# Regrouping the start of an attention and expert layer: token chunks fetched first, normalising spread over four engines

## The edit

- All four token chunks are fetched ahead of the first key and query weights.
- The roots' refinement of each chunk moves from VectorE to GpSimd (the last chunk's stays on VectorE). Tiles are normalised by GpSimd, VectorE or ScalarE by a table: the last chunk by VectorE alone.
- The high and low parts of the values are made by GpSimd in four chunks. The low parts of the turned tokens are no longer staged and subtracted: the low parts of the values are turned by TensorE and copied by ScalarE, two chunks before step 0 and two in steps 0 and 1.
- silu of the conditioning is an exponential with three small VectorE operations, so one function table serves the start of ScalarE.
- The core's own tokens are turned first; 8 units, not 9, run before step 0; the low query part of group 1 is taken in step 1; what `LATER` lists for steps 1 to 5 comes one step later; TensorE does 26 matmuls whose result nobody reads, in gaps of the start.

```diff
-START_UNITS = UNITS_H + 1
-UNITS_BY_STEP = [3] + [4] * 5 + [3] * 2 + [2] * (STEPS - 8)
+START_UNITS = UNITS_H
+UNITS_BY_STEP = [4] * 6 + [3] * 2 + [2] * (STEPS - 8)
...
-NORM_BY = [["dve", "pool", "pool", "pool"]] * (KEY_CHUNKS - 1) + [["dve", "dve", "pool", "pool"]]
+NORM_BY = [["pool", "pool", "pool", "dve"], ["dve", "dve", "act", "act"], ["dve", "dve", "dve", "act"], ["dve"] * 4]
...
+IDLE_BANK, IDLE_WORK = START_FILLS["z3"], (11, 4, 7, 4)
...
             rows_in(0)
             sp.dma_start(silu_c[:, 0:1], C).then_inc(c_in, 16)
             sp.dma_start(wmod[:, 0:2 * P], WMOD[:, 0:2 * P]).then_inc(wmod_in[0], 16)
-            wk_pairs(0)
             rows_in(1)
-            wq_pairs(0)
             rows_in(2)
             rows_in(3)
+            wk_pairs(0)
+            wq_pairs(0)
+            sp.dma_start(wmod[:, 2 * P:6 * P], WMOD[:, 2 * P:6 * P]).then_inc(wmod_in[1], 16)
             wk_pairs(1)
             wq_pairs(1)
-            sp.dma_start(wmod[:, 2 * P:6 * P], WMOD[:, 2 * P:6 * P]).then_inc(wmod_in[1], 16)
             wk_pairs(2)
...
-            for t in norm_tiles["pool"]:
-                pool.wait_ge(shift_ok, t // 4 + 1)
-                pool.tensor_scalar(z_aug[:, t, 1:P], x[:, t, 1:P], rstd[:, t:t + 1], shift[:, t:t + 1], ALU.mult, ALU.add
-                                   ).then_inc(normed["pool"], 1)
-            for n in range(KEY_CHUNKS):
-                cols = slice(BANK * n, BANK * (n + 1))
-                pool.wait_ge(staged, n + 1)
-                pool.tensor_tensor(zt_low[:, cols], staging(n), zt_high[:, cols].bitcast(F32), ALU.subtract
-                                   ).then_inc(zt_low_ok, 1)
-            pool.wait_ge(zv_high_ok, 1)
-            pool.tensor_tensor(zv_low[:, :, :], z_aug[:, :, :], zv_high[:, :, :].bitcast(F32), ALU.subtract
-                               ).then_inc(zv_low_ok, 1)
+            def chunk_root(n):
+                tiles = slice(4 * n, 4 * n + 4)
+                r, v, w, cube, more, minus = (a[:, tiles] for a in (rstd, half_var, newton, root_cube, root_more, shift))
+                if n == 0:
+                    pool.wait_ge(mv_ok, 1)
+                pool.wait_ge(half_ok, n + 1)
+                pool.tensor_scalar(minus, mv[:, tiles, 0], -1.0, None, ALU.mult).then_inc(chunk_steps, 1)
+                pool.wait_ge(root_ok, n + 1)
+                pool.tensor_tensor(w, r, r, ALU.mult).then_inc(chunk_steps, 1)
+                pool.tensor_tensor(cube, r, v, ALU.mult).then_inc(chunk_steps, 1)
+                pool.tensor_scalar(more, r, 1.5, None, ALU.mult).then_inc(chunk_steps, 1)
+                pool.wait_ge(chunk_steps, CHUNK_OPS * n + 3)
+                pool.tensor_tensor(cube, cube, w, ALU.mult).then_inc(chunk_steps, 1)
+                pool.wait_ge(chunk_steps, CHUNK_OPS * n + 5)
+                pool.tensor_tensor(r, cube, more, ALU.add).then_inc(chunk_steps, 1)
+                pool.wait_ge(chunk_steps, CHUNK_OPS * n + 6)
+                pool.tensor_tensor(minus, minus, r, ALU.mult).then_inc(chunk_steps, 1)
+            def normalise(n):
+                pool.wait_ge(chunk_steps, CHUNK_OPS * n + 6)
+                for t in [t for t in norm_tiles["pool"] if t // 4 == n]:
+                    pool.tensor_scalar(z_aug[:, t, 1:P], x[:, t, 1:P], mv[:, t, 0:1], rstd[:, t:t + 1], ALU.subtract, ALU.mult
+                                       ).then_inc(normed["pool"], 1)
+            def values_high(n):
+                tiles = slice(4 * n, 4 * n + 4)
+                for by, tiles_by in norm_tiles.items():
+                    done = sum(t < 4 * (n + 1) for t in tiles_by)
+                    if done:
+                        pool.wait_ge(normed[by], done)
+                pool.wait_ge(consts, 6)
+                pool.tensor_copy(zv_high[:, tiles, :], z_aug[:, tiles, :]).then_inc(zv_high_ok, 1)
+            def values_low(n):
+                tiles = slice(4 * n, 4 * n + 4)
+                pool.wait_ge(zv_high_ok, n + 1)
+                pool.tensor_tensor(zv_low[:, tiles, :], z_aug[:, tiles, :], zv_high[:, tiles, :].bitcast(F32), ALU.subtract
+                                   ).then_inc(zv_low_ok, 1)
+            chunk_root(0)
+            normalise(0)
+            values_high(0)
+            chunk_root(1)
+            chunk_root(2)
+            values_low(0)
+            for n in range(1, KEY_CHUNKS):
+                values_high(n)
+                values_low(n)
...
-            act.preload_act_table_set("silu_and_others")
+            act.preload_act_table_set("natural_log_exp_and_others")
             act.wait_ge(c_in, 16)
-            act.activation(silu_c[:, 1:2], silu_c[:, 0:1], ACT.Silu).then_inc(silu_c_ok, 1)
-            act.wait_ge(silu_c_ok, 1)
-            act.wait_ge(consts, 1)
-            act.activation(c_wide[:, :], ones[:, :], ACT.Copy, scale=silu_c[:, 1:2]).then_inc(c_wide_ok, 1)
+            act.activation(silu_c[:, 1:2], silu_c[:, 0:1], ACT.Exp, scale=-1.0).then_inc(exp_c_ok, 1)
...
+            def normalise(n):
+                act.wait_ge(chunk_steps, CHUNK_OPS * (n + 1))
+                for t in [t for t in norm_tiles["act"] if t // 4 == n]:
+                    act.activation(z_aug[:, t, 1:P], x[:, t, 1:P], ACT.Identity, bias=shift[:, t:t + 1], scale=rstd[:, t:t + 1]
+                                   ).then_inc(normed["act"], 1)
+            def turned_tokens(n):
+                act.copy(zt_high[:, BANK * n:BANK * (n + 1)], filled_by(f"z{n}")).then_inc(act_took, 1)
+            def turned_lows(n):
+                act.copy(zt_low[:, BANK * n:BANK * (n + 1)], filled_by(f"low{n}")).then_inc(act_took, 1)
+            def later_modulation():
+                bank = psum[:, MODS2_BANK, :]
+                act.wait_ge(mods2_filled, 1)
+                act.copy(mods[:, 2:3], bank[:, 0:1])
+                act.add(mods[:, 3:4], bank[:, 1:2], 1.0)
+                act.copy(gate_rows[:, :], bank[:, P:3 * P]).then_inc(mods2_taken, 1)
             act.wait_ge(consts, CONST_EPS)
             chunk_root(0)
+            modulation()
+            act.activation(c_wide[:, :], ones[:, :], ACT.Copy, scale=silu_c[:, 1:2]).then_inc(c_wide_ok, 1)
+            bank = filled_by("own")
+            act.activation(a_own[:, :], bank[:, 0:OWN], ACT.Identity, bias=mods[:, 0:1], scale=mods[:, 1:2]).then_inc(act_took, 1)
+            chunk_root(1)
             act.wait_ge(zeroed, 1)
             key_weights(slice(0, 1), filled_by("bk_first")[:, 0:P], act_took)
-            chunk_root(1)
+            chunk_root(2)
             query_key_weights(slice(0, 1), filled_by("m_first")[:, 0:2 * P], act_took)
-            bank = filled_by("own")
-            act.activation(a_own[:, :], bank[:, 0:OWN], ACT.Identity, bias=mods[:, 0:1], scale=mods[:, 1:2]).then_inc(act_took, 1)
-            chunk_root(2)
+            turned_tokens(0)
+            normalise(1)
+            chunk_root(3)
+            start_queries(0)
+            normalise(2)
+            turned_tokens(1)
+            turned_tokens(2)
             key_weights(slice(1, 4), filled_by("bk0")[:, 0:3 * P], act_took)
-            start_queries(0)
-            chunk_root(3)
-            def turned_tokens(n):
-                act.copy(zt_high[:, BANK * n:BANK * (n + 1)], filled_by(f"z{n}")).then_inc(act_took, 1)
-            def stage(n):
-                act.copy(staging(n), start_bank(f"z{n}")).then_inc(staged, 1)
-            turned_tokens(0)
+            turned_tokens(3)
+            turned_lows(0)
+            later_modulation()
+            turned_lows(1)
             query_key_weights(slice(1, 2), filled_by("m0")[:, 0:2 * P], act_took)
-            turned_tokens(1)
-            stage(0)
-            bank = filled_by("mods2")
-            act.copy(mods[:, 2:3], bank[:, 0:1])
-            act.add(mods[:, 3:4], bank[:, 1:2], 1.0)
-            act.copy(gate_rows[:, :], bank[:, P:3 * P]).then_inc(act_took, 1)
-            stage(1)
-            for n in range(2, KEY_CHUNKS):
-                turned_tokens(n)
-                stage(n)
-            for by, tiles in norm_tiles.items():
-                act.wait_ge(normed[by], len(tiles))
-            act.wait_ge(consts, 6)
+            query_key_weights(slice(2, 4), filled_by("m1"), act_took)
             start_queries(1)
-            act.copy(zv_high[:, :, :], z_aug[:, :, :]).then_inc(zv_high_ok, 1)
-            query_key_weights(slice(2, 4), filled_by("m1"), act_took)
...
+                if s < 2:
+                    turned_lows(2 + s)
...
+            def last_chunk_root(k):
...
+            def normalise_chunk(n):
+                if n < KEY_CHUNKS - 1:
+                    dve.wait_ge(chunk_steps, CHUNK_OPS * n + 6)
+                else:
+                    dve.wait_ge(last_root, 3)
+                for k, t in enumerate([t for t in norm_tiles["dve"] if t // 4 == n]):
+                    if n == KEY_CHUNKS - 2:
+                        last_chunk_root(k)
+                    normalise(z_aug, t, x, slice(1, P)).then_inc(normed["dve"], 1)
...
```

(212 more changed lines are left out.)

41 lines of the change are left out of this document (12 added, 29 removed).

## The program it belongs to

```python
mod = (_silu(L0_c) @ L0_wmod).reshape(L0_c.shape[0], 6, 1, -1)
sa, ca, ga, sb, cb, gb = (mod[:, 0], mod[:, 1], mod[:, 2], mod[:, 3], mod[:, 4], mod[:, 5])
ga = (2 * (ga >= 0) - 1) * jnp.maximum(jnp.abs(ga), 0.25)   # gb likewise
h = _layernorm(x, axis=-1) * (1 + ca) + sa       # x: 1 x 2048 x 128
# attention: 16 heads of 64, no mask, over all 2048 tokens
q, k, v = (h @ W_qkv).reshape(b, s, 16, 64, 3)[..., 0], ...
x = x + ga * (softmax(q @ k.T / 8) @ v).reshape(b, s, 1024) @ W_out
h = _layernorm(x, axis=-1) * (1 + cb) + sb
# experts: top 2 of 8, DIM 128, HID 256, silu(h W1) * (h W2) W3, weighted
x = x + gb * _L0_ffn_ref(h, Wg, W1, W2, W3)
```

## Baseline

| what | value |
| --- | --- |
| median of 3 runs | 287.07 us |
| profiled execution, its own time | 286.95 us |
| its span on the slowest core (core 6) | 285.4 us |
| TensorE matmul busy | 267.3 us (94% of the span) |
| VectorE busy | 208.5 us (73%) |
| ScalarE busy | 178.0 us (62%) |
| GpSimd busy | 86.5 us (30%) |
| chain that ended last, TensorE share | 87% |
| mean granted TensorE clock, cores 0 to 7 | 0.999 to 1.000 |

### Its profile

The page is one execution under the profiler, slowest core; times in us unless marked ns, Lnnn a source line. Parts: engine busy times, 40 slices in busy tenths (PEclk is TensorE's granted clock), DMA queues, the critical chain, the costliest instruction groups (busy, mean ns, idle before and its releaser), DMA issues.

```text
span 285.4 us, 5087 instructions; the slowest of 8 cores (284.1 to 285.4 us)
## 1 busy us (share of the span) xinstructions
PE 267.3 (94%) x1427; PEld 226.5 (79%) x1427; DVE 208.5 (73%) x384; ACT 178.0 (62%) x226; POOL 86.5 (30%) x113
## 2 busy tenths in 40 slices
PE   1497999989999999999999999999999999998986
PEld 1285789978878888888888888888888899996766
DVE  4587865686878668868888888889888544566871
ACT  2676665555665675576556766666666677754661
POOL 5268576760000000000000699999500000000210
PEclk9999999999999999999999999999999999999999
DMA  5950000000000000000039100000000000000000
GB/s 154 240 105 3 0 0 2 0 4 0 0 2 1 0 2 1 0 2 0 0 92 288 65 0 3 0 0 3 1 0 2 1 0 2 0 3 0 0 5 20
DMA packets 3875, 7.16 MB, mean 25 GB/s; under 512 B 620, under 2 KB 2440, under 8 KB 3464
## 3 DMA queue, kind: packets, MB, share of 16 engines
q1 hardware_dynamic: 3848, 6.84, 8.7%
HBM read 6.69 MB, written 0.13 MB: 24 GB/s over the span
## 4 chain that ended last, share of the span: by engine, by line
PE 87%; DMA 3%; DVE 3%; issue 3%; ACT 2%; SPq 1%; DVEq 0%; ACTq 0%
PE psum L1179 11%; PE psum L1314 10%; PE psum L1313 10%; PE psum L1315 10%; PE psum L1345 10%; PE psum L1346 10%; PE psum L1355 10%; DMA wk<-wk_dram 3%; PE psum L1108 3%; PE psum L1253 2%; PE psum L1096 2%; PE psum L1102 1%; DVE max_parts L842 1%; PE psum L1241 1%; PE psum L1430 1%
## 5 line engine op out<-in xcount | busy, mean ns | idle before, releaser
L842 DVE TENSOR_REDUCE max_parts<-psum 128x1 f32<-128x512 f32 x128 | 86.7, 689 | 33.9 <-PE psum L1179 31.1
L667 ACT ACTIVATE probs<-psum 128x1024 f32<-128x1024 f32 x63 | 64.8, 1028 | 63.9 <-PE psum L1315 62.6
L356 DVE TENSOR_TENSOR p_low<-probs,p_high 128x1024 fp32r<-128x1024 f32 x58 | 74.8, 1289 | 10.3 <-ACT p_high L672 9.5
L672 ACT CAST p_high<-probs 128x1024 fp32r<-128x1024 f32 x63 | 66.3, 1053 | 8.8
L1313 PE MATMUL psum<-q_high,zt_high 128*128 128x512 f32 (+1 forms) x160 | 59.8, 373 | 0.0
L1314 PE MATMUL psum<-q_low,zt_high 128*128 128x512 f32 (+1 forms) x160 | 55.7, 348 | 0.0
L1315 PE MATMUL psum<-q_high,zt_low 128*128 128x512 f32 (+1 forms) x160 | 55.6, 348 | 0.0
L1345 PE MATMUL psum<-p_high,zv_high 128*128 128x512 f32 (+1 forms) x160 | 53.4, 347 | 0.0
L1346 PE MATMUL psum<-p_high,zv_low 128*128 128x512 f32 (+1 forms) x160 | 53.4, 347 | 0.0
L1179 PE MATMUL psum<-zt_high,q_high 128*128 128x512 f32 x128 | 51.0, 401 | 1.7 <-DVE max_parts L842 1.3
L1355 PE MATMUL psum<-p_low,zv_high 128*128 128x512 f32 (+1 forms) x160 | 40.4, 350 | 0.0
(11 more groups left out here) (146 smaller groups left out, 287.6 us busy)
## 6 DMA issues: line engine op xcount, KB each, us to landing
w<-w_dram SPq DMA_DIRECT2D x3, 1024.0 KB, 10.7
x<-x_dram SPq DMA_DIRECT2D x4, 256.0 KB, 4.0
wv<-wv_dram SPq DMA_DIRECT2D x1, 512.0 KB, 11.0
wout_pairs<-wout_dram SPq DMA_DIRECT2D x2, 256.0 KB, 9.7
wmod<-wmod_dram SPq DMA_DIRECT2D x1, 256.0 KB, 8.8
wk<-wk_dram SPq DMA_DIRECT2D x1, 256.0 KB, 9.4
wq_t<-wq_t_dram SPq DMA_DIRECT2D x1, 256.0 KB, 10.1
wk<-wk_dram SPq DMA_DIRECT2D x1, 192.0 KB, 8.6
```

The source lines that it names most:

```text
L356: engine.tensor_tensor(p_low[:, s % SLOTS, :], probs[:, s % 2, :], p_high[:, s % SLOTS, :].bitcast(F32), ALU.subtract).then_inc(low_ok[by], 1)
L667: act.activation(probs[:, s % 2, :], psum[:, SCORE + 2 * (s % 2):SCORE + 2 * (s % 2) + 2, :] .rearrange("p a n -> p (a n)"), ACT.Exp, scal ...
L672: act.copy(p_high[:, s % SLOTS, :], probs[:, s % 2, :]).then_inc(high_ok, 1)
L842: dve.tensor_reduce(max_parts[:, g % 2, n:n + 1], aux_bank(work), AX_X, ALU.max).then_inc(aux_taken, 1)
```

## Timing with the edit

Slower: a run takes 0.88% more time than it did.

The changed kernel takes 289.79 us (median of 4 runs, 289.77 to 290.1), the kernel before 287.19 us in the same comparison: 1.0088 times as long, 95% interval 1.0065 to 1.0112. It became slower by 2.6 us, where 0.9 us less was forecast.

The account below looks back on a forecast made before the run. The prediction took TensorE to bound the kernel from step 0 on: step 0 2.2 us earlier, less 1.0, 0.2 and 0.1 given back, nets 0.9 us, so 286.2 us, range 284.3 to 288.0.

Parts of the forecast that it names:

- 2.2 earlier forecast: Start: step 0 was to begin near 25.0 us, 2.2 us earlier than before.
- That key weights and queries no longer set the start: Start: weights and queries no longer waited for, own tokens turned by about 9.5 us, the maxima waiting for VectorE instead.
- That VectorE would be done normalising at 17.7 us, 18.2 with GpSimd competing: VectorE in the start: statistics, 9 tiles at 0.30 and three root operations sum to 17.7 us, or 18.2.
- The rival that the prediction named: Start: GpSimd's root chains and copies hold normalising until 20.5 us, time 288.4 us; slower by over 0.2% given 0.21.
- That only VectorE bounded the maxima: Before step 0: maxima wait for VectorE and end 5.1 us after normalising, at 23.3 us; 1.7 us more to step 0.
- That 1.3 us would be given back in the steps: Steps after the start: turns 1.0, one maximum 0.2 and group 1's low query part 0.1 us lost again.
- The eight transposes, put at 1.0: Steps 0 and 1: eight turns moved there cost about 1.0 us on TensorE, at 0.5 to 0.6 for four.
- The maximum that moved into step 0, put at 0.2: Steps: one maximum moved in from the start costs 0.2 us.

## Review

### Why the prediction was wrong

The main cause: the start did not get shorter, because GpSimd's new work on the values' parts was on the path of step 0. With that work moved behind VectorE's last tile and TensorE no longer made to wait for it (two chunks' turned low parts taken from the tokens themselves instead), step 0's exponential came at 26.8 us instead of 29.2, and an undisturbed core took 284.1 us instead of 286.6. Between the 0.9 us gained that were forecast and the 2.6 us lost there are 3.5 us: 2.5 of them are this start (2.2 earlier forecast, 0.3 later measured), the other 1.0 lies in the wider spread of the cores and outside the spans.

- **That key weights and queries no longer set the start: held.** Key weights had been waited for until 13.4 us; in the changed kernel the chain back from step 0 runs through the maxima and normalising on VectorE and roots and tiles on GpSimd.
- **That VectorE would be done normalising at 17.7 us, 18.2 with GpSimd competing: this step failed.** It was a sum of VectorE's own durations with 0.5 us put on for GpSimd; the last tile came at 20.2. Three of its operations ran 1.22, 0.70 and 1.42 us instead of 0.16, 0.34 and 0.34, each beside a GpSimd operation of 1.29, 0.61 and 1.26 us. With GpSimd's work put later the last tile came at 17.6, as the sum without GpSimd had it. The rival that the prediction named, GpSimd's root chains and its copies beside VectorE holding normalising back to 20.5 us with a time of 288.4, is what happened up to that point, by its second half: with the root chains left in place and only the value parts moved, the delay was gone. The Trainium skill, GPSIMD Engine Reference, Specifications, lists GpSimd's SBUF interfaces as shared with VectorE, with contention for VectorE instructions in a two-port mode or with two SBUF inputs; by that the trace agrees: the product of two SBUF operands was held for the whole subtraction. The trace does not tell which of the two cases the normalising operations are. Maxima that read PSUM were not held: before, eight took 5.09 us beside GpSimd subtractions of 4.98 us.
- **That only VectorE bounded the maxima: a second miss under the first.** The turns of low parts stand between the maxima in TensorE's program and need GpSimd's subtraction of their chunk. In the changed kernel VectorE's lateness hid it; with GpSimd's work moved later, TensorE waited 0.96 and 1.11 us there, and only 0.7 of the 2.6 us won at the last tile arrived at step 0. With the wait gone too, step 0 came about where the forecast had it, near 25.0 us and 2.2 earlier: the negated maxima were ready at 24.7 us, and the exponential came 2.1 us earlier than before (medians of the cores). That a kernel without these waits would give the right result as well was not shown: the run left out the low parts that TensorE had waited for.
- **That 1.3 us would be given back in the steps: the size held, its makeup did not.** From the first to the seventh exponential the changed kernel loses 1.3 us on the kernel before. That the size came out was luck, as two wrong terms made up for each other. The eight transposes, put at 1.0, cost 0.1 to 0.2 (measured by leaving them out). The maximum that moved into step 0, put at 0.2 by TensorE's time, goes with 0.96: with the transposes gone, the same stretch of step 0 and 1 took 4.87 us against 3.91 before, with one maximum more in it, and TensorE waited 0.49 us for VectorE there. This is read from the rows; no run left the maximum out alone.
- **What the prediction did not have: TensorE's clock.** 15 of 32 core executions of the changed kernel had a stretch of 3.4 us at a granted clock of about 0.5, the 1.2 GHz level, and their spans are 0.8 us longer (287.4 against 286.6). As the slowest core counts, each run pays, at least two of its cores having the stretch. On three of the four profiled cores with it, it followed VectorE's delay, a gap of 2.4 us in TensorE's work; on the fourth it came beside the extra matmuls. Leaving these out removed the stretch and 0.8 us of time (288.97 us), which is not clear of the noise, and just 0.2 us of it lay in the largest span, so the clock's share in the time is not settled.

Summed up: 0.3 us for a step 0 that begins later rather than 2.2 us earlier, 1.3 for the steps, about 0.5 for the wider spread of the cores (the largest span stood 0.5 above the undisturbed median before and 1.0 after), and 0.5 outside the spans, unexplained (0.7 when the runs beside the experiments stand for the kernel before): together the 2.6 us.

### What to carry to other kernels

A GpSimd operation on SBUF is not free beside VectorE: before moving work to it, mark in the trace which VectorE operations would run at that time. Here a product of two SBUF operands and the normalising of tiles were held until GpSimd's subtraction ended; maxima from PSUM, and a small reduction from SBUF, were not. When one wait is shortened, look on the other engines for the operation that will stand there next, above all a side product between links of the critical chain. Price work that moves by the engine that bounds the place where it lands: the same maximum was 0.2 us of TensorE's time, and 0.96 us in steps that VectorE bounds (0.69 of work and a wait of 0.26 for the scores behind it).

### What the runs showed of the hardware

- VectorE's 128x4 product of two SBUF operands took 1.22 us instead of 0.16 when GpSimd began a 128x512 subtraction (1.29 us) 0.09 us earlier; a 128x127 `tensor_scalar` took 1.42 instead of 0.34 beside one of 1.26 us. Not every SBUF operation is held: in the kernel before a reduction of 128x8 values in SBUF (35.04 us, core 6) took 0.16 us within a GpSimd subtraction of 128x1024 (34.03 to 36.43 us), as it did at 25.52 us without one:

```profile
34.03 2.40 POOL L356 TENSOR_TENSOR p_low<-probs,p_high 128x1024 fp32r<-128x1024 f32 x1 [3.03 <-ACT p_high L672]
35.04 0.16 DVE L847 TENSOR_REDUCE max_q<-max_parts 128x2 f32<-128x8 f32 x1
```

- The record of the granted clock does not show the slow beginning: without extra matmuls it stands at 1.00 while the first query products take 2.01 us, and 1.03 with them.
- Filling TensorE's early gaps halved the first query products in the changed kernel (2.01 to 1.03 us), and brought no time: in the kernel before it gave 1.0013 (0.9999 to 1.0027), with 46 of 80 core executions at half clock for 3.4 us at a place where they ended no later than the others. In spans it was worth something where nothing else held the start: with GpSimd's value parts moved, undisturbed cores took 285.8 us with the extra matmuls and 286.6 without.
- The time that a run takes beyond its largest span was 1.5 us before and 2.2 us after the change (medians), 1.5 to 1.6 us in four of the other kernels and 2.2 and 2.4 us in two; no run told why.
